# A graph layer on one Trainium2 core: one pair of edge groups summed on chip, windows projected for two groups at once, ranks made a pair ahead

## The chip, the cores and the metric

One core of one Trainium2 chip. The metric is the device time of one execution of the program, in microseconds (us).

## The reference, cut to what matters

The layer has 3125 nodes with 64 features and 53125 edges, sorted by `dst`. For each edge it makes a hidden vector of 128 from the node `dst` and the edge's 64 attributes, sums these by `src`, divides by the count, and runs two small dense layers per node.

```python
h = maximum(layernorm(x), 0)
msg = concatenate([h[dst], edge_attr])            # 53125 x 128
t = relu(msg @ W1a.T + b1a) @ W1b.T + b1b
agg = segment_sum(t, src) / maximum(counts, 1)
z = relu(concatenate([h, agg]) @ W2a.T + b2a) @ W2b.T + b2b
out = x + concatenate([z, h]) @ Wr.T + br
```

## The kernel before, in words

**Groups, pairs and buckets.** The edges are padded to 52 groups of 1024 (`NG`), that is 26 pairs, and each group is 8 tiles of 128 edges (`K`). Edges come in the order of `dst`, but must be summed by `src`. A node's bucket is `src` modulo 25, so there are 25 buckets of 125 nodes. The kernel sorts the hidden vectors into buckets by writing them to DRAM (`slots_dram`) with indirect DMAs, reads the buckets back, and sums each with one-hot matmuls. The 26 pairs are cut into five phases of 8, 8, 5, 3 and 2 pairs (`PAIRS`). A phase's region holds `C` = 6, 6, 4, 3 and 2 tiles of 128 slots per bucket.

**Per pair, VectorE (DVE).** `ranks_a` compares the bucket of each of the pair's 2048 edges with 26 numbers and scans the result. Two small matmuls on TensorE (`ranks_before`, `ranks_on`, both on rows of `bank` 6) carry the counts over partitions and pairs. `ranks_b` adds them up, and writes the slot numbers (`pos_i`) and a mark for the node (`pay[..., MARK]`). `onehot(g)` compares the destinations `dstb` with a window of 64 nodes for each 256 edges, and writes the upper half of `eo`.

**Per group, TensorE (PE).** `project_windows(g)` multiplies four windows of 64 nodes with the first weights (L823). ScalarE copies the result to `pw` (`copy_window`, L720). `hidden(g)` runs 8 tiles of 128 edges against `eo` (L857); the one-hot rows pick the node's projection, the other rows are the edge attributes. A matmul in float32 shows as two in the trace. `relu(g)` on ScalarE (L728) writes `pay`, a ring of four groups (`PB`).

**Per group, GpSimd (POOL).** Eight indirect DMAs (L377) scatter the group's rows to `slots_dram`. Both `relu(g)` and `ranks_b` wait for the scatters of group g - 4 to have landed.

**Rounds.** A round loads up to 12 tiles of a phase's buckets into `rows`, a ring of four. DVE makes 12 one-hots (`hots`, L489), TensorE sums (`sum_round`, L873), DVE adds the result to `sums` (`take`, L500 and L503). A list written out ahead (`after`, `TILES_A_GROUP` = 20) says after which group each round comes: rounds of 12 tiles, one a group, stand after groups 17 to 28 (phase 0), 33 to 44 (phase 1) and 45 to 51 (phase 2). Eleven more come behind the last group (`left_over`), and the nine rounds of the last phase, 6 tiles each, are the tail, with the node's dense layers between them. Between groups 7 and 15 TensorE also makes the parts of the output that need only `h`: `h_part` (L884, and its bias L885), and `z_part` (L894), which ScalarE copies to `zh` (L766).

**Order.** Each engine works its instructions off in the order of the program. On TensorE a pair is: `ranks_before(i)`, then for each group `project_windows(g + 1)`, `hidden(g)`, after the first `ranks_on(i)`, and the rounds of `after[g]`. On DVE it is `ranks_a(i)`, both `onehot`, `ranks_b(i)`, then for each round `hots(r)` and `take(r - 1)`. The queue of SyncE (SP) brings `dstb`, edges, clears of the next phase's region, and rounds, in one order.

Of the kernel before, what the change touches and what calls it, by code (L numbers as in the profile page):

```python
# [7 lines left out]
def gnn_layer(nc, x_chunks, x, src_cols, dst, dst_blocks, dst_cols, edges_T, w_early, w_late, out):  # L8
# [3 lines left out]
    N, D = x.shape  # L12
    HID = 128
# [8 lines left out]
    LEAD = 24  # L22
# [3 lines left out]
    def window(j):  # L26
        return min(max(STEP * j + j // CARRY - LEAD, 0), N - WS)

# [4 lines left out]
    PAIRS = [8, 8, 5, 3, 2]  # L33
    NPH = len(PAIRS)
    STARTS = [sum(PAIRS[:ph]) for ph in range(NPH + 1)]
    assert STARTS[-1] == NP

    def expected(ph):
        edges = min(E_REAL, STARTS[ph + 1] * 2 * GE) - STARTS[ph] * 2 * GE
        return edges / NB  # L40
# [14 lines left out]
    EB, DB, WB, PB = 3, 3, 2, 4  # L55

    TPR = 12
    rounds = []
    for ph in range(NPH):
        m = min(3, TPR // C[ph])  # L60
        for b0 in range(0, NB, m):
            rounds.append((ph, b0, min(m, NB - b0)))
    first_round = [min(r for r, v in enumerate(rounds) if v[0] == ph) for ph in range(NPH)] + [len(rounds)]
    NT0 = first_round[NPH - 1]
    RR = 4
    TILES_A_GROUP = 20

    after = [[] for _ in range(NG)]
    waiting = list(range(NT0))
    for g in range(NG):  # L70
        tiles = 0
        while waiting:
            ph, b0, m = rounds[waiting[0]]
            if g < 2 * STARTS[ph + 1] + 1 or tiles + m * C[ph] > TILES_A_GROUP:
                break
            tiles += m * C[ph]
            after[g].append(waiting.pop(0))
    left_over = waiting

    with ExitStack() as ctx:  # L80
# [12 lines left out]
        marks = sb("marks", [128, BN])  # L93
        bucket_row = sb("bucket_row", [128, NQ])
# [6 lines left out]
        wl = sb("wl", [128, 712])  # L101
# [4 lines left out]
        bias_row = sb("bias_row", [1, D])  # L106
        w1b, w2a_r, w2a_h, w2b = (wl[0:D, k * 128:(k + 1) * 128] for k in range(4))
        wrz, wrh = wl[0:D, 512:512 + D], wl[0:D, 576:576 + D]
        b2a, b1b, b2b = wl[:, 640:641], wl[0:D, 641:642], wl[0:D, 642:643]
        br = wl[0:1, 648:648 + D]  # L110

        xs = sb("xs", [BN, NB, D])
        xc = sb("xc", [BN, NB, D])
        h = sb("h", [BN, NB, D])
        stat = sb("stat", [BN, 4, NB])
        hT = sb("hT", [D + 1, N])
        pst = sb("pst", [BN, NB, HID])
# [3 lines left out]
        starts = sb("starts", [WS, 13 * CARRY])  # L121
        lane = sb("lane", [WS, NW])
# [15 lines left out]
        pos = sb("pos", [128, 3, PK])  # L138
        pos_i = sb("pos_i", [128, PB, K], i32)
        region_fill = sb("region_fill", [1, NQ])  # L140

        dstb = sb("dstb", [WS, DB, GE], i32)
# [4 lines left out]
        oh2 = sb("oh2", [128, 2, TPR, BN])  # L147
# [911 lines left out]
```

## Time and profile before

| What | Value |
|---|---|
| Time, median of 3 runs | 739.84 us (738.78 to 742.45) |
| The profiled execution: its time | 743.48 us |
| The profiled execution: its span | 741.8 us |
| Mean granted TensorE clock | 0.721 |
| Scatter instructions on POOL | 416, the first at 15.96 us, the last ends at 681 us |

The profile shows one execution; its own time lies 1.7 us over its span and 3.6 us over the median of the runs. A profile's busy time says how much an engine worked, the idle time before a group of instructions what it waited for. A wait that is put down to "remote" ended by something that the profile has no instruction for.

### The profile page before, as it was taken

Reading aid. Unit: us, or ns where it says so; the run is one execution under the profiler, and the core shown is the slowest. Engines: PE = TensorE matmul, PEld = TensorE weight load, DVE = VectorE, ACT = ScalarE, POOL = GpSimd, SP = SyncE. Lnnn points to the kernel's source line nnn. Section 1 sums busy time; section 2 is a strip of 40 time slices with the busy share of each in tenths; the row PEclk is TensorE's granted clock in tenths of the full one; section 3 lists DMA queues with packets and bytes.
Section 4 is the critical chain, followed back from the end, with each engine's and each line's share of the span. In section 5 each row is a group of like instructions: output and inputs, shape, how many; then the busy total and the mean of one; then the engine's idle time right before and its main releaser. Section 6 shows DMA issues by size and latency. Waiting matters only on the chain.

```text
span 741.8 us, 8332 instructions
## 1 busy us (share of the span) xinstructions
PE 468.1 (63%) x2606; PEld 399.7 (54%) x2606; DVE 348.2 (47%) x1241; ACT 103.4 (14%) x152; POOL 417.1 (56%) x442
## 2 busy tenths in 40 slices
PE   5466449989335756664755357376465565864986
PEld 5355337767234746564745246365365455764864
DVE  7384013345214726454634163446265266723896
ACT  2222011203010101110111101011011011110012
POOL 3766745567575575565657576565565565655000
PEclk9656556666556777685966568595697697977998
DMA  8935234424146557457424467376474363634741
GB/s 228 329 105 161 88 98 145 127 88 121 60 131 193 172 154 240 131 175 234 147 73 144 132 227 238 116 216 204 133 249 146 122 201 118 221 105 135 222 122 46
DMA packets 54904, 116.79 MB, mean 157 GB/s; under 512 B 9748, under 2 KB 31229, under 8 KB 54858
## 3 DMA queue, kind: packets, MB, share of 16 engines
q1 hardware_dynamic: 41545, 85.61, 38.0%
q0 software_dynamic: 13312, 30.63, 13.0%
q8 instruction: 22, 0.36, 0.2%
q14 instruction: 25, 0.20, 0.1%
HBM read 68.66 MB, written 47.60 MB: 157 GB/s over the span
## 4 chain that ended last, share of the span: by engine, by line
PE 29%; another core or an unknown queue 26%; DVE 19%; issue 18%; SPq 3%; DMA 3%; ACT 1%; DVEq 0%; ACTq 0%
PE bank L873 13%; PE bank L857 7%; DVE oh L489 7%; PE bank L823 3%; DVE eo L479 3%; PE bank L884 2%; PE bank L885 2%; DMA dstb<-in_dst 2%; DMA rows<-slots_dram 1%; DVE pos L463 1%; DVE incl L453 1%; PE bank L962 1%; DVE slot_t L462 1%; DVE slot_t L460 1%
## 5 line engine op out<-in xcount | busy, mean ns | idle before, releaser
L377 POOL DMA_INDIRECT slots_dram<-pay,pos_i x416 | 412.8, 992 | 263.1 <-issue 128.8
L873 PE MATMUL bank<-rows,oh 128*125 128x129 f32 x1050 | 164.9, 322 | 91.4 <-issue 54.3
L857 PE MATMUL bank<-pw,eo 128*128 128x128 f32 x832 | 164.9, 349 | 77.9 <-issue 76.9
L873 PEld LDWEIGHTS bank<-rows,oh 128*125 128x125 f32 x1050 | 155.4, 233 | 99.7 <-issue 58.9
L857 PEld LDWEIGHTS bank<-pw,eo 128*128 128x128 f32 x832 | 140.9, 250 | 99.4 <-issue 99.2
L489 DVE TENSOR_SCALAR oh<-marks,rows 128x125 f32<-128x125 f32 x525 | 109.1, 294 | 48.6 <-DMA rows<-slots_dram 32.6
L823 PE MATMUL bank<-we_in,hT 65*64 65x128 f32 x416 | 73.8, 328 | 35.2 <-issue 33.7
L823 PEld LDWEIGHTS bank<-we_in,hT 65*64 65x64 f32 x416 | 56.6, 165 | 48.7 <-issue 45.7
L720 ACT COPY pw<-bank 64x512 f32<-64x512 f32 x52 | 30.0, 577 | 352.8 <-remote 275.1
L728 ACT ACTIVATE pay<-bank 128x1024 f32<-128x1024 f32 x52 | 53.1, 1022 | 161.7 <-remote 122.3
L479 DVE TENSOR_SCALAR eo<-dstb,lane 64x256 f32<-64x256 int32 x208 | 64.1, 373 | 7.8 <-issue 7.8
L460 DVE TENSOR_TENSOR slot_t<-incl,bank 128x416 f32<-128x416 f32 x26 | 15.1, 582 | 90.8 <-remote 72.5
L503 DVE TENSOR_TENSOR sums<-sums,bank 125x387 f32<-125x387 f32 (+2 forms) x31 | 14.7, 475 | 88.8 <-remote 79.0
L548 DVE TENSOR_TENSOR xr<-xr,bank 125x448 f32<-125x448 f32 (+1 forms) x4 | 2.3, 571 | 73.9 <-PE bank L885 50.2
L453 DVE TENSOR_TENSOR_SCAN incl<-restart,eq 128x416 f32<-128x416 f32 x26 | 26.8, 1029 | 0.9
L500 DVE COPY sums<-bank 125x258 f32<-125x258 f32 (+1 forms) x13 | 5.3, 408 | 43.0 <-remote 37.7
L884 PE MATMUL bank<-wl,hT 64*125 64x64 f32 x50 | 17.9, 456 | 8.9 <-ACT bias_row L736 8.9
L463 DVE TENSOR_REDUCE pos<-slot_t 128x16 f32<-128x416 f32 x26 | 22.2, 853 | 0.9
L843 PE MATMUL bank<-rowcnt,not_below 128*128 128x26 bf16 x26 | 5.1, 197 | 25.0 <-issue 25.0
L884 PEld LDWEIGHTS bank<-wl,hT 64*125 64x125 f32 x50 | 13.4, 316 | 13.0 <-ACT bias_row L736 10.3
L843 PEld LDWEIGHTS bank<-rowcnt,not_below 128*128 128x128 bf16 x26 | 3.0, 117 | 26.9 <-issue 26.6
L885 PE MATMUL bank<-bias_row,ones_row 1*125 1x64 f32 x50 | 16.1, 419 | 0.0
(128 smaller groups left out, 222.6 us busy)
## 6 DMA issues: line engine op xcount, KB each, us to landing
rows<-slots_dram SPq DMA_DIRECT2D x32, 864.0 KB
dstb<-in_dst SPq DMA_DIRECT2D x52, 256.0 KB
eo<-in_edges_T SPq DMA_DIRECT2D x52, 256.0 KB
slots_dram<-pay,pos_i POOLq DMA_INDIRECT x416
slots_dram<-zeros SPq DMA_DIRECT2D x6, 864.0 KB
rows<-slots_dram SPq DMA_DIRECT2D x8, 648.0 KB
slots_dram<-zeros SPq DMA_DIRECT2D x6, 756.0 KB
rows<-slots_dram SPq DMA_DIRECT2D x10, 432.0 KB
```

The lines of the kernel that those rows point to most:

```text
L377: pool.indirect_dma_start(out=slots_dram[:, :], out_offset=bass.IndirectOffsetOnAxis(ap=pos_i[:, u, k:k + 1], axis=0), in_=pay[:, u, k, :] ...
L453: link(V.tensor_tensor_scan(incl[:].rearrange(flat), restart[:].rearrange(flat), eq[:].rearrange(flat), 0.0, ALU.mult, ALU.add))
L463: link(V.tensor_reduce(pos[:, 0, :], slot_t[:].rearrange("p b k -> p k b"), axis=AX.X, op=ALU.add))
L479: V.tensor_scalar(eo[0:WS, g % EB, a * HB:(a + 1) * HB], dstb[:, g % DB, a * HB:(a + 1) * HB], lane[:, j:j + 1], None, ALU.is_equal).then_ ...
L489: last = V.tensor_scalar(oh2[:, r % 2, t, :], marks[:], rows[:, r % RR, t, MARK:SW], None, ALU.is_equal)
L720: A.copy(pw[0:WS, g % WB, :, :], bank[0:WS, 7, :].rearrange("p (k h) -> p k h", h=HID)).then_inc(S["pc"], 1)
L728: A.activation(pay[:, u, :, 0:HID], bank[:, b:b + 2, :].rearrange("p b (k h) -> p (b k) h", h=HID), ACT.Relu).then_inc(S["rl"], 1)
L823: last = T.matmul(bank[0:WS, 7, k * HID:(k + 1) * HID], hT[:, n0:n0 + WS], we_in[0:D + 1, :], start=True, stop=True, skip_group_check=True)
L857: last = T.matmul(bank[:, 2 * (g % 2) + k // 4, (k % 4) * HID:(k % 4 + 1) * HID], eo[:, u, k * 128:(k + 1) * 128], pw[:, g % WB, a, :], st ...
L873: last = T.matmul(bank[0:BN, 4 + r % 2, v * SW:(v + 1) * SW], oh2[:, r % 2, n, :], rows[:, r % RR, n, 0:SW], start=(t == 0), stop=(t == C[ ...
L884: T.matmul(o_b, hT_bucket[:, b0 + v, :], wrh, start=True, stop=False, skip_group_check=True)
L885: last = T.matmul(o_b, ones_row[:, 0:BN], bias_row[:], start=False, stop=True, skip_group_check=True)
```

## The change

1. **One pair is summed on chip.** Pair 2 (groups 4 and 5, `DENSE_PAIRS`) is not ranked and not scattered. Its relu goes to a tile of its own (`dense`), and each of the 25 buckets is summed from it in a round of its own: 16 one-hots of 128 x 125 on DVE (`firsts` against `dense_at`), 16 matmuls (32 in the trace), one add to `sums`.
2. **Phases** become 8, 8, 5, 3 and 1 pairs of the 25 that are scattered, so the tail's rounds have 3 tiles and not 6.
3. **Rounds by a new list.** From group 7 on, each group gets up to about 28 tiles: rounds of sums first (two of 12 tiles a group), then at most one dense round, then node rounds (`check`, `h`, `z`). The list comes out as: one dense round and two node rounds after groups 7 to 13; one dense round after 14 to 18, 26 to 34 and 41 to 43; two rounds of sums after 19 to 24, 35 to 40 and 45 to 48 (groups 25, 41 and 49 take the odd last ones); three of 9 tiles after 51. Six are left behind the last group. `h` and `z` rounds share the banks 4 and 5 with the sums, and are added up by DVE (`take`); the bias is now a row of the weights, so its matmuls are gone.
4. **Projection by pairs.** `project_windows(i)` has four matmuls for two groups, each with 128 nodes (the two halves of the partitions), and the second group of a pair uses the lower half of `eo` and `pw`. `copy_window` runs two groups ahead.
5. **Ranks a pair ahead.** `ranks_a(j + 1)` and `ranks_before(j + 1)` come in the middle of the pair before; in the pair itself DVE does `ranks_b` first and the two `onehot` after it.
6. **Scatters** are issued without a bounds check; `ranks_b` takes the minimum with a row number beyond the region in the instruction that converts to integers.
7. Smaller ones: every `sums` add is an add onto zeros; stores of `out` come as 112 and 13 partitions; `dstb` has four half buffers.

```diff
-    PAIRS = [8, 8, 5, 3, 2]
+    DENSE_PAIRS = [2]
+    DK = 2 * K
+    PAIRS = [8, 8, 5, 3, 1]
...
+    ROUNDS_FROM, A_GROUP, LEFT = 7, 28, {"sum": 10, "dense": 16, "h": 4, "z": 4, "check": 0}
+    for g in range(ROUNDS_FROM, NG):
+        room = A_GROUP
+        for queue in queues:
+            while queue and room >= LEFT[queue[0][0]]:
+                kind, ph = queue[0][:2]
+                if kind == "sum" and g < FIRST_GROUP[ph + 1] + 1:
+                    break
+                room -= matmuls(queue[0])
+                after[g].append(len(rounds))
+                rounds.append(queue.pop(0))
+                if kind == "dense":
+                    break
...
-            for g in range(NG):
-                u = g % PB
+            for n, g in enumerate(SCATTER_GROUPS):
+                u = n % PB
...
-                                            in_=pay[:, u, k, :], in_offset=None, bounds_check=SLOTS - 1, oob_is_err=False
-                                            ).then_inc(s_sc[u], 16)
+                                            in_=pay[:, u, k, :], in_offset=None, bounds_check=None).then_inc(s_sc[u], 16)
...
-                    V.tensor_copy(pos_i[:, u, :], pos[:, 2, (g % 2) * K:(g % 2 + 1) * K]).then_inc(S["pos"], 1)
+                    V.tensor_tensor(pos_i[:, u, :], pos[:, 2, v * K:(v + 1) * K], beyond[:, u, :], ALU.min).then_inc(S["pos"], 1)
...
+                if kind == "dense":
+                    dve.wait_ge(S["dr"], ph + 1)
+                    for t in range(DK):
+                        last = V.tensor_scalar(oh2[:, r % 2, t, :], firsts[:], dense_at[:, ph, b0, t:t + 1], None, ALU.is_equal)
+                    last.then_inc(S["ohd"], 1)
+                    return
...
+            ranks_a(0)
             for i in range(NP):
-                ranks_a(i)
+                j = SCATTER_PAIRS.index(i) if i in SCATTER_PAIRS else None
+                if j is None:
+                    dense_places(DENSE_PAIRS.index(i))
+                elif j:
+                    ranks_b(j)
                 onehot(2 * i)
...
+                for r in after[2 * i]:
+                    hots(r)
+                    if r >= 1:
+                        take(r - 1)
+                if j is not None and j + 1 < len(SCATTER_PAIRS):
+                    ranks_a(j + 1)
+                for r in after[2 * i + 1]:
+                    hots(r)
+                    if r >= 1:
+                        take(r - 1)
...
-                for k in range(KW):
-                    n0 = window(KW * g + k)
-                    last = T.matmul(bank[0:WS, 7, k * HID:(k + 1) * HID], hT[:, n0:n0 + WS], we_in[0:D + 1, :], start=True, stop=True,
+                for c in range(KW):
+                    n0 = PAD_L + window(i, c)
+                    last = T.matmul(bank[:, 7, c * HID:(c + 1) * HID], hT_all[:, n0:n0 + 2 * WS], we_in[0:D + 1, :], start=True, stop=True,
                                     skip_group_check=True)
...
+                elif kind == "dense":
+                    pe.wait_ge(S["ohd"], dense_no[r] + 1)
+                    for t in range(DK):
+                        last = T.matmul(o[0:BN, 0:SW], oh2[:, r % 2, t, :], dense[:, 2 * ph + t // K, t % K, :],
+                                        start=(t == 0), stop=(t == DK - 1), skip_group_check=True)
...
+                    hidden(g)
+                    if g % 2 == 0 and 0 < i < NP - 1:
+                        project_windows(i + 1)
+                    if g % 2 == 0 and j is not None:
+                        ranks_on(j)
+                    if g % 2 == 1 and j is not None and j + 1 < len(SCATTER_PAIRS):
+                        if j + 1 in STARTS:
+                            ranks_from(STARTS.index(j + 1))
+                        ranks_before(j + 1)
```

## Rows read from the trace of the kernel before

**Rows 1.** The page: share of the engines, and the chain that ended last, by engine.

```profile
PE 468.1 (63%) x2606; PEld 399.7 (54%) x2606; DVE 348.2 (47%) x1241; ACT 103.4 (14%) x152; POOL 417.1 (56%) x442
...
PE 29%; another core or an unknown queue 26%; DVE 19%; issue 18%; SPq 3%; DMA 3%; ACT 1%; DVEq 0%; ACTq 0%
```

**Rows 2.** Groups by form: count | busy us, mean ns of one | idle before, releaser.

```profile
L377 POOL DMA_INDIRECT slots_dram<-pay,pos_i x416 | 412.8, 992 | 263.1 <-issue 128.8 <-ACT pay L728 126.9 <-DVE pos_i L471 7.4
L873 PE MATMUL bank<-rows,oh 128*125 128x129 f32 x1050 | 164.9, 322 | 91.4 <-issue 54.3 <-DVE oh L489 36.5
L489 DVE TENSOR_SCALAR oh<-marks,rows 128x125 f32<-128x125 f32 x525 | 109.1, 294 | 48.6 <-DMA rows<-slots_dram 32.6 <-issue 15.8
L823 PE MATMUL bank<-we_in,hT 65*64 65x128 f32 x416 | 73.8, 328 | 35.2 <-issue 33.7 <-ACT pw L720 0.8 <-ACT hT L714 0.5
L885 PE MATMUL bank<-bias_row,ones_row 1*125 1x64 f32 x50 | 16.1, 419 | 0.0
L460 DVE TENSOR_TENSOR slot_t<-incl,bank 128x416 f32<-128x416 f32 x26 | 15.1, 582 | 90.8 <-remote 72.5 <-PE bank L839 15.5 <-issue 2.7
L503 DVE TENSOR_TENSOR sums<-sums,bank 125x129 f32<-125x129 f32 x3 | 0.9, 285 | 3.3 <-remote 3.3
```

**Rows 3.** Timeline of POOL: start us, us, instruction, idle time before it.

```profile
513.33 0.97 POOL L377 DMA_INDIRECT slots_dram<-pay,pos_i  x1 [4.73 <-ACT pay L728]
514.60 0.97 POOL L377 DMA_INDIRECT slots_dram<-pay,pos_i  x1 [0.30 <-issue]
...
540.41 0.97 POOL L377 DMA_INDIRECT slots_dram<-pay,pos_i  x1 [6.66 <-ACT pay L728]
```

**Rows 4.** Windows of TensorE: us, busy (matmuls), granted clock, DMA share, GB/s.

```profile
511.50:524.50 13.00, 11.94 (x70) 0.71 0.70 216
524.50:536.40 11.90, 3.35 (x8) 0.55 0.48 149
537.00:551.00 14.00, 11.54 (x89) 0.91 0.69 204
```

**Rows 5.** Timeline, 519 to 539 us, all engines.

```profile
519.55 2.90 PE L873 MATMUL bank<-rows,oh 128*125 128x129 f32 x24 [0.22 <-issue]
...
521.98 1.02 ACT L728 ACTIVATE pay<-bank 128x1024 f32<-128x1024 f32 x1 [5.57 <-remote]
...
536.44 1.78 PEld L857 LDWEIGHTS bank<-pw,eo 128*128 128x128 f32 x8 [1.11 <-issue]
...
536.59 0.42 DVE L503 TENSOR_TENSOR sums<-sums,bank 125x258 f32<-125x258 f32 x1 [14.01 <-remote]
```

**Rows 6.** Windows of stages: us, busy (count) of each engine, clock, DMA share, GB/s.

```profile
118.77:243.06 124.29, 85.35 (x349) 65.46 (x348) 40.46 (x124) 18.96 (x26) 79.15 (x81) 0.64 0.43 129
243.06:387.34 144.28, 92.76 (x559) 82.59 (x559) 71.37 (x261) 17.29 (x22) 87.00 (x89) 0.74 0.53 164
387.34:449.04 61.70, 31.96 (x175) 29.10 (x175) 24.60 (x92) 7.79 (x10) 39.71 (x41) 0.62 0.52 163
449.04:540.41 91.37, 53.75 (x327) 47.44 (x326) 40.38 (x149) 11.01 (x14) 55.64 (x56) 0.72 0.60 183
540.41:621.52 81.11, 48.82 (x307) 42.05 (x306) 38.57 (x147) 9.61 (x12) 47.85 (x49) 0.79 0.54 168
```

**Rows 7.** Timeline of the rounds left over and of the tail.

```profile
690.54 1.83 DVE L489 TENSOR_SCALAR oh<-marks,rows 128x125 f32<-128x125 f32 x9
692.75 1.83 DVE L489 TENSOR_SCALAR oh<-marks,rows 128x125 f32<-128x125 f32 x9
...
717.54 1.24 DVE L489 TENSOR_SCALAR oh<-marks,rows 128x125 f32<-128x125 f32 x6
721.16 1.25 DVE L489 TENSOR_SCALAR oh<-marks,rows 128x125 f32<-128x125 f32 x6
```

**Rows 8.** Timeline: a scatter beside twelve one-hots.

```profile
291.19 2.62 DVE L489 TENSOR_SCALAR oh<-marks,rows 128x125 f32<-128x125 f32 x12 [1.83 <-issue]
292.73 1.03 POOL L377 DMA_INDIRECT slots_dram<-pay,pos_i  x1 [0.31 <-issue]
```

More of the change, by code:

```diff
@@ L78, in gnn_layer, with matmuls @@
-    left_over = waiting
+            sum_rounds.append(("sum", ph, b0, min(m, NB - b0)))
+    tail_rounds = [v for v in sum_rounds if v[1] == NPH - 1]
+    dense_rounds = [("dense", e, b, 1) for e in range(len(DENSE_PAIRS)) for b in range(NB)]
+    node_rounds = [("check", 0, 0, 0)]
+    node_rounds += [("h", 0, b, min(H_BUCKETS, NB - b)) for b in range(0, NB, H_BUCKETS)]
+    node_rounds += [("z", 0, b, min(Z_BUCKETS, NB - b)) for b in range(0, NB, Z_BUCKETS)]
+    def matmuls(v):
+        kind, ph, b0, m = v
+        return m * C[ph] if kind == "sum" else DK if kind == "dense" else 2 * m
@@ new lines, in gnn_layer @@
+    assert not queues[1] and not queues[2]
+    left_over = list(range(len(rounds), len(rounds) + len(queues[0])))
+    rounds += queues[0] + tail_rounds
+    NT0 = len(rounds) - len(tail_rounds)
+    sum_no = {r: n for n, r in enumerate(r for r, v in enumerate(rounds) if v[0] == "sum")}
+    round_of = {n: r for r, n in sum_no.items()}
+    dense_no = {r: n for n, r in enumerate(r for r, v in enumerate(rounds) if v[0] == "dense")}
+    first_round = [min(r for r, v in enumerate(rounds) if v[0] == "sum" and v[1] == ph) for ph in range(NPH)]
@@ L80, in gnn_layer, with last_touch @@
+    def last_touch(r):
+        kind, ph, b0, m = rounds[r]
+        return max([q for q in range(r) if rounds[q][0] in ("sum", "dense") and rounds[q][2] < b0 + m and b0 < rounds[q][2] + rounds[q][3]],
+                   default=None)
     with ExitStack() as ctx:
@@ L208, in round_tiles @@
         def round_tiles(r):
-            ph, b0, m = rounds[r]
-            return rows[:, r % RR, 0:m * C[ph], :]
+            kind, ph, b0, m = rounds[r]
+            return rows[:, sum_no[r] % RR, 0:m * C[ph], :]
         def scatters_of(u, g):
@@ L484, in hots @@
-                n = m * C[ph]
-                dve.wait_ge(s_rows[r % RR], loads_of_ring(r))
+                kind, ph, b0, m = rounds[r]
+                if kind not in ("sum", "dense"):
+                    return
                 if r >= 2:
                     dve.wait_ge(S["ag"], r - 1)
-                for t in range(n):
-                    last = V.tensor_scalar(oh2[:, r % 2, t, :], marks[:], rows[:, r % RR, t, MARK:SW], None, ALU.is_equal)
+                if kind == "dense":
[3 more added lines that the diff above has]
+                    last.then_inc(S["ohd"], 1)
+                    return
@@ L490, in hots @@
+                dve.wait_ge(s_rows[sum_no[r] % RR], loads_of_ring(r))
+                for t in range(m * C[ph]):
+                    last = V.tensor_scalar(oh2[:, r % 2, t, :], marks[:], rows[:, sum_no[r] % RR, t, MARK:SW], None, ALU.is_equal)
                 last.then_inc(S["oh2"], 1)
             def summed(r):
-                ph, b0, m = rounds[r]
+                kind, ph, b0, m = rounds[r]
                 return bank[0:BN, 4 + r % 2, 0:m * SW].rearrange("p (v w) -> p v w", w=SW)
             def take(r):
-                ph, b0, m = rounds[r]
+                kind, ph, b0, m = rounds[r]
@@ L749, in _ @@
             evacuate_hT(1)
+            copy_window(2)
             copy_window(3)
```

368 lines of the change are left out of this document (182 added, 186 removed).

## The prediction

> **What bounds the kernel now.** I read the shares of the engines and the chain first. No engine is full: TensorE 63%, POOL 56%, DVE 47% of the span, and a quarter of the chain is put down to a releaser that the profile can't name [rows 1]. So this is a kernel of waits. The groups of instructions say whose: POOL's 416 scatters are 413 us of work and 263 us of idle time; 129 us of that is the 0.30 us between any two scatters, 127 us is waiting for the relu [rows 2]. POOL's timeline gives the pattern. A scatter takes 0.97 us and the next one starts 1.28 us after it, so a group of eight costs 10.2 us; two groups go out in one burst of 20.4 us, then POOL stands still for 4.7 to 6.7 us until the next relu [rows 3]. Bursts and gaps make up the whole stretch from 16 to 681 us, and 61 us of left-over rounds and tail follow.
>
> The windows of TensorE say why the relu is late. In the first 13 us around a burst it starts 70 matmuls, in the next 12 us eight, though nothing that the program makes it wait for is missing; once POOL has stopped, it does 89 in 14 us [rows 4]. The timeline shows the same for its signals: the round at 519.55 is done by 522.5, but DVE's add, which waits for it, starts at 536.59, with TensorE's return to full speed at 536.44, some 3 us after the burst's last scatter [rows 5]. I call this the hold: late in a burst TensorE crawls and its signals are held, until the scatters have landed. What the hold is I can't say from this trace; that it costs a gap of about 5 us a burst is what counts.
>
> Last, the pace by stage. With no rounds or only node parts a group takes 124.29 / 10 = 12.4 us and 61.70 / 5 = 12.3 us; with one round of 12 tiles a group it takes 91.37 / 7 = 13.1 us and 81.11 / 6 = 13.5 us [rows 6]; the two take 172.48 us for 13 groups, 13.3 us each. Groups are the scatters in brackets by eight. So a round of 12 tiles (24 matmuls, 12 one-hots, one add) costs about 0.9 us a group where its own work is far more: it is mostly, but not all, hidden beside the scatters.
>
> **The change, part by part,** against the profiled execution (span 741.8 us, time 743.5 us).
>
> *Two groups fewer scattered.* 16 x 1.28 = 20.4 us, and with them one gap of some 5 us: -25 us. POOL can use it only if group 6 is ready when group 3 is out. TensorE has three groups' hidden matmuls to make in that time and no rounds yet, so I add no loss.
>
> *Work that comes in.* The dense pair is 25 rounds of 16: 400 one-hots at 109.1 / 525 = 0.208 us is 83 us of DVE, and 800 matmuls at 164.9 / 1050 = 0.157 us is 126 us of TensorE [rows 2]; 25 adds of 0.285 us are 7 us more. Going out are half of the projection (208 matmuls at 0.177 us, 37 us), the bias (16 us) and 25 tiles of the tail. TensorE goes to some 468 + 126 - 37 - 16 - 8 = 533 us, DVE to some 435 us. Neither is full in sum, so the question is what the pace makes of it. A dense group has 32 - 4 = 28 more matmuls than an empty one, by the slope of 0.9 us for 24 this is 1.05 us; 24 groups (14 to 18, 26 to 34, 42 to 44, and 7 to 13 with the node rounds, for which I take 0.2 more each) run at 13.4 to 13.6 us. A group with two rounds has 44 more: 1.65 us, 14.0 us; these are 18 (19 to 25, 35 to 41, 45 to 48). Three at the end take 13.2. Five scattered groups before the rounds take 12.4. The sum is 5 x 12.4 + 7 x 13.6 + 17 x 13.4 + 18 x 14.0 + 3 x 13.2 = 676 us, against 665 us before: +11 us, the 25 us saved already in it. The slope is from one round a group; for two it may be steeper. If nothing more than the light pace of 12.4 were paid, 620 us would do (-45); if all beyond the first 24 matmuls cost their own 0.157 us, a two-round group takes 12.4 + 0.9 + 3.1 = 16.4 us and a dense one 13.9: 43 us and 9 us more, 728 us (+63). I take the slope, since it is from the same instructions in the same loop.
>
> *Ranks a pair ahead.* DVE's first add in `ranks_b` waits 15.5 us in all for the small rank matmul behind a round on TensorE, and 72.5 us for held signals [rows 2]. With the matmul half a pair earlier the first goes: -15 us. The second is a wait that the hold sets and that moves to another instruction: 0. Bounds: 0, if POOL's gap is set by the hold alone, and -40. What the new order costs is that both `onehot` now stand behind `ranks_b`, whose first wait is for the landing of the scatters four groups back; for that I take nothing, since the landing is a burst old, and it is the place of my slower rival.
>
> *Scatters without a bounds check.* No row shows one. Above, the scatter stays at 0.97 us; below, nothing in the trace excludes that some of it goes: 0.1 us each would be 40 us in the bursts. The nearest row is the scatter itself, so I take 0. The minimum with `beyond` replaces a conversion of the same size: 0.
>
> *Tail.* Left-over rounds of 9 tiles run at 2.2 us each on DVE, tail rounds at 3.6 us, 1.25 of it for six one-hots [rows 7]. Three one-hots less in eight rounds is 5 us; behind group 51 there are 75 tiles in place of 103, three rounds, 7 us. Stores of `out` on more queues: 0. Together -12 us. Less on the path here is certain, as POOL is done.
>
> *Hidden.* `copy_window` two ahead, the node rounds taken by DVE and not ScalarE (seven adds), the clear of `sums`, the fourth half of `dstb`: beside the scatters, some 5 us of DVE if that cover were gone.
>
> **A rule weighed against the trace.** Each scatter beside one-hots takes 1.03 us and not 0.97 [rows 8]. The Trainium skill, "SBUF - State Buffer", section "SBUF: two separate sides", says that GpSimd can't write the descriptors of its DMAs while VectorE runs an instruction that takes both of its ports, such as a float32 copy within SBUF. By this rule 400 more one-hots could block POOL for all of their time. The trace does not bear it out: twelve one-hots in 2.62 us stretched a scatter by 0.06 us.
>
> **Sum.** 741.8 + 11 - 15 - 12 = 726 us of span, 727.5 us as the profile's own time; this profile lay 3.6 us over the median, so 724 us.
>
> **Rivals.**
> - *My forecast: the scatters' cadence stays at two groups a burst, with gaps a little longer.* 36%, 705 to 736 us.
> - *Longer bursts or cheaper scatters.* If the earlier ranks and projections let a third group into the burst, a gap falls on three groups and not two: 30.7 + 5 is 11.9 us a group, 12.5 before; 25 us. With 0.05 us less a scatter (20 us) the time is 724 - 25 - 20 = 680 us. For it: bursts of 24 scatters do occur where few rounds run. Against it: TensorE has more to do in each burst. 18%, 660 to 705 us.
> - *No change.* The slope and the tail alone: 741.8 + 11 - 12 = 741, that is 739 us, if the ranks were never on the path. 10%, 736 to 744 us.
> - *Slower: the even group comes late too.* Now the relu in the middle of a burst ends at 523.0 and POOL wants it at 523.8 [rows 5]; there is 1 us to spare. In the new order `ranks_b` (3 us) stands ahead of the one-hots that this group needs, and a second round ahead of its matmuls. Where that takes more than the 1 us, a burst holds one group, TensorE meets the hold with rounds unfinished, and the gap comes every 10 us. At 2 us more for each of 18 two-round groups and 1 us for each of 24 dense groups this is +60 us: 724 + 60 = 784 us. It decides from about a third of that on (20 us). For it: TensorE would have 533 us of work in some 740, and the hold leaves it 12 us in 25 at full speed. Against it: the clock. It was granted 0.91 in the busy window and 0.55 in the idle one, the higher of two levels (2.4 against 1.2 GHz), so a denser TensorE also runs faster. 33%, 744 to 800 us.
> - *The one-hots hold POOL up.* If each new one-hot blocked it for its 0.208 us: +83 us, 807 us. Rows 8 speak against it: 3%.
>
> **How the numbers follow.** Change and no change part at 0.5%, about 3.7 us, which is what three runs can tell. Faster is 36 + 18 = 54%, same 10%, slower 36%. The likeliest case is 724 us, its own range 705 to 736. For eight in ten I leave out the best tenth and the worst tenth: 678 to 788 us.
>
> **What the profile after would show.** The scatters: 400, and 1.28 us apart if the missing check is worth nothing. The gaps: some 24, each 5 to 7 us, and one scatter stage of 660 us (16 to about 676); the stage of sums after group 19 at 14.0 us a group and the dense stage at 13.4. The add at the head of `ranks_b` waits no longer for the rank matmul. TensorE busy near 533 us, DVE near 435 us, clock over 0.75. The tail takes 48 us from the last scatter. I am wrong if the two-round groups take over 15 us each (then the hold multiplies the work), if bursts of 8 scatters prevail, or if the scatters themselves take another time than 0.97 us.

## The result and the profile after

The changed kernel takes 760.9 us (median, 755.7 to 777.6), the kernel before beside it 740.3 us (736.2 to 743.4): a ratio of 1.025, 95% interval 1.021 to 1.028. The forecast was 724 us; the time went the other way. The profiled execution took 763.96 us, its span is 762.2 us, 20.4 us more than before. Four of the changed kernel's ten runs took 771 to 778 us at the same granted clock; the ratio is made without them.

Shares of the engines and the chain, on the page of the changed kernel; they answer to [rows 1].

```profile
PE 485.5 (64%) x3096; PEld 440.1 (58%) x3096; DVE 433.7 (57%) x1650; ACT 100.5 (13%) x145; POOL 399.6 (52%) x428
...
PE 35%; issue 23%; another core or an unknown queue 20%; DVE 18%; ACT 2%; DMA 1%; SPq 1%; DVEq 0%; ACTq 0%
```

TensorE is 17 us busier, VectorE 85 us, and neither is full. The groups by form (busy us, mean ns of one, idle time before them) answer to [rows 2].

```profile
L425 POOL DMA_INDIRECT slots_dram<-pay,pos_i x400 | 395.0, 987 | 299.7 <-ACT pay L807 178.1 <-issue 121.2 <-DVE pos_i L524 0.3
L936 PE MATMUL bank<-pw,eo 128*128 128x128 f32 x832 | 147.8, 334 | 95.5 <-issue 65.4 <-DVE eo L539 30.1
L959 PE MATMUL bank<-dense,oh 128*125 128x129 f32 x800 | 110.4, 297 | 18.2 <-issue 17.7
L510 DVE TENSOR_TENSOR slot_t<-incl,bank 128x416 f32<-128x416 f32 x25 | 14.6, 582 | 30.4 <-remote 30.1 <-PE bank L918 0.3
L571 DVE TENSOR_TENSOR sums<-sums,bank 125x129 f32<-125x129 f32 x29 | 8.3, 286 | 112.9 <-remote 88.0 <-PE bank L959 18.0 <-issue 6.9
```

POOL's wait for the relu is 178 us where it was 127. The wait at the head of `ranks_b` for the small rank matmul is gone (0.3 us, before 15.5), as the change wanted. But the wait for held signals stayed and moved: at `ranks_b` it fell from 72.5 to 30.1 us, at the add that takes a round out of PSUM it rose from 117 to 154 us (all its forms). And the hidden matmuls wait 30 us for their edge one-hots, a wait of 0.2 us in the kernel before.

Next the windows by stage, each from the first scatter of one stage to that of the next: us, busy time (count) of TensorE, its weight loads, VectorE, ScalarE and POOL, the granted clock, DMA share, GB/s. The last but one ends with the last scatter, the last is what follows it. They answer to [rows 6].

```profile
16.38:83.88 67.50, 34.02 (x211) 30.96 (x210) 37.70 (x109) 19.05 (x32) 40.76 (x40) 0.72 0.65 189
83.88:194.45 110.57, 74.39 (x410) 62.74 (x411) 56.90 (x213) 10.68 (x14) 55.56 (x56) 0.78 0.31 93
194.45:262.28 67.83, 46.73 (x301) 42.61 (x300) 36.36 (x144) 8.46 (x11) 39.23 (x40) 0.75 0.44 135
262.28:359.56 97.28, 67.10 (x456) 62.40 (x455) 63.32 (x253) 11.00 (x14) 54.77 (x57) 0.81 0.57 176
359.56:473.57 114.01, 74.87 (x481) 69.53 (x481) 60.58 (x243) 14.44 (x18) 71.59 (x72) 0.76 0.41 123
473.57:574.35 100.78, 68.15 (x475) 63.71 (x475) 62.79 (x254) 10.93 (x14) 55.10 (x56) 0.82 0.66 204
574.35:608.30 33.95, 19.17 (x130) 17.81 (x130) 16.33 (x62) 5.00 (x7) 23.58 (x25) 0.80 0.47 143
608.30:670.00 61.70, 40.58 (x282) 38.60 (x281) 35.36 (x139) 6.30 (x8) 31.19 (x33) 0.83 0.56 173
670.00:700.22 30.22, 12.98 (x69) 12.60 (x69) 8.68 (x36) 2.05 (x2) 23.21 (x24) 0.67 0.42 145
700.22:762.20 61.98, 38.73 (x258) 31.30 (x258) 42.65 (x166) 7.78 (x18) 0.00 (x1) 0.86 0.31 92
```

So five groups at 13.5 us, the seven with dense and node rounds at 15.8, five dense at 13.6, the three two-round stages at 13.9, 14.4 and 15.4, the dense stages between them at 12.7 and 11.3 (the last of these three groups has no round), the last three groups at 10.1. The scatters end at 700.2 us and 62 us follow.

Six gaps between scatters are over 9 us, 9.6 to 13.2 us (none was before). The timeline of one shows how they come about; it answers to [rows 3] and [rows 5].

```profile
477.95 0.27 PE L952 MATMUL bank<-rows,oh 128*125 128x129 f32 x1 [0.88 <-issue]
...
479.38 0.27 PE L952 MATMUL bank<-rows,oh 128*125 128x129 f32 x1 [1.16 <-issue]
...
482.51 0.96 POOL L425 DMA_INDIRECT slots_dram<-pay,pos_i  x1 [0.30 <-issue]
...
486.56 0.42 DVE L571 TENSOR_TENSOR sums<-sums,bank 125x258 f32<-125x258 f32 x1 [12.58 <-remote]
486.90 0.58 DVE L510 TENSOR_TENSOR slot_t<-incl,bank 128x416 f32<-128x416 f32 x1
...
489.74 2.31 DVE L539 TENSOR_SCALAR eo<-dstb,lane 64x256 f32<-64x256 int32 x8
490.19 3.49 PEld L936 LDWEIGHTS bank<-pw,eo 128*128 128x128 f32 x16 [3.43 <-issue]
...
494.01 1.02 ACT L807 ACTIVATE pay<-bank 128x1024 f32<-128x1024 f32 x1 [26.07 <-PE bank L936]
...
495.80 0.96 POOL L425 DMA_INDIRECT slots_dram<-pay,pos_i  x1 [12.33 <-ACT pay L807]
```

From 477 on TensorE makes one matmul record in 1.4 to 2.1 us: the hold. The add stands still for 12.58 us and is let go 3 us after the last scatter has ended. Only then come `ranks_b` (2.8 us), the edge one-hots, the hidden matmuls, the relu, one after the other, while POOL does nothing. Four of the six long gaps look like this one; the one that ends at 73.76 us follows the dense pair, and in the one that ends at 292.00 us `ranks_b` takes no part. Of the 50 groups 15 now go out alone, with POOL idle for over 2 us ahead of them and behind them; before it was 5 of 52. The account of the scatter stage closes with that: 665 us before, less 20 us for 16 scatters, less 5 us for a shorter scatter (13 ns by the median), and 43 us more of gaps make 683 us; measured are 684.

### The profile page after: what moved, and what is told of

Read it like the earlier page. It is cut to its first block, busy times and chain, and to the rows that moved or that the text cites. A ratio compares the mean times of both kernels' runs of the same rounds, so it can differ in the third digit from the quotient of the medians.

```text
span 762.2 us, 9369 instructions
## 1 busy us (share of the span) xinstructions
PE 485.5 (64%) x3096; PEld 440.1 (58%) x3096; DVE 433.7 (57%) x1650; ACT 100.5 (13%) x145; POOL 399.6 (52%) x428
## 4 chain that ended last, share of the span: by engine, by line
PE 35%; issue 23%; another core or an unknown queue 20%; DVE 18%; ACT 2%; DMA 1%; SPq 1%; DVEq 0%; ACTq 0%
PE bank L952 12%; PE bank L936 11%; PE bank L959 6%; DVE oh L551 4%; PE bank L902 3%; DVE oh L556 3%; DVE eo L539 2%; DVE pos L513 1%; DVE slot_t L512 1%; PE bank L963 1%; DVE slot_t L510 1%; PE bank L1033 1%; DVE incl L502 1%; PE bank L966 1%
## 5 line engine op out<-in xcount | busy, mean ns | idle before, releaser
L425 POOL DMA_INDIRECT slots_dram<-pay,pos_i x400 | 395.0, 987 | 299.7 <-ACT pay L807 178.1
L936 PE MATMUL bank<-pw,eo 128*128 128x128 f32 x832 | 147.8, 334 | 95.5 <-issue 65.4
L952 PE MATMUL bank<-rows,oh 128*125 128x129 f32 x1000 | 149.0, 307 | 86.8 <-issue 62.9
L952 PEld LDWEIGHTS bank<-rows,oh 128*125 128x125 f32 x1000 | 137.7, 217 | 96.5 <-issue 95.5
L571 DVE TENSOR_TENSOR sums<-sums,bank 125x129 f32<-125x129 f32 (+2 forms) x69 | 27.2, 394 | 201.0 <-remote 153.9
L959 PE MATMUL bank<-dense,oh 128*125 128x129 f32 x800 | 110.4, 297 | 18.2 <-issue 17.7
L556 DVE TENSOR_SCALAR oh<-marks,rows 128x125 f32<-128x125 f32 x500 | 102.8, 288 | 27.5 <-DMA rows<-slots_dram 26.7
L959 PEld LDWEIGHTS bank<-dense,oh 128*125 128x125 f32 x800 | 103.8, 207 | 22.7 <-issue 22.1
L551 DVE TENSOR_SCALAR oh<-firsts,dense_at 128x125 f32<-128x125 f32 x400 | 81.1, 289 | 0.7 <-issue 0.3
L902 PE MATMUL bank<-we_in,hT 65*128 65x128 f32 x208 | 39.8, 353 | 3.1 <-issue 2.4
L902 PEld LDWEIGHTS bank<-we_in,hT 65*128 65x128 f32 x208 | 37.7, 270 | 4.9 <-issue 4.9
L794 ACT COPY pw<-bank 64x512 f32<-64x512 f32 x52 | 30.1, 578 | 25.0 <-PE bank L902 8.9
L510 DVE TENSOR_TENSOR slot_t<-incl,bank 128x416 f32<-128x416 f32 x25 | 14.6, 582 | 30.4 <-remote 30.1
L963 PEld LDWEIGHTS bank<-wl,hT 65*125 65x125 f32 x50 | 12.0, 329 | 15.5 <-DVE sums L571 15.5
```

The source lines that it names most:

```text
L425: pool.indirect_dma_start(out=slots_dram[:, :], out_offset=bass.IndirectOffsetOnAxis(ap=pos_i[:, u, k:k + 1], axis=0), in_=pay[:, u, k, :] ...
L551: last = V.tensor_scalar(oh2[:, r % 2, t, :], firsts[:], dense_at[:, ph, b0, t:t + 1], None, ALU.is_equal)
L556: last = V.tensor_scalar(oh2[:, r % 2, t, :], marks[:], rows[:, sum_no[r] % RR, t, MARK:SW], None, ALU.is_equal)
L794: A.copy(pw[p, g % WB, :, :], bank[p, 7, :].rearrange("p (k h) -> p k h", h=HID)).then_inc(S["pc"], 1)
L902: last = T.matmul(bank[:, 7, c * HID:(c + 1) * HID], hT_all[:, n0:n0 + 2 * WS], we_in[0:D + 1, :], start=True, stop=True, skip_group_check ...
L936: last = T.matmul(bank[:, 2 * (g % 2) + k // 4, (k % 4) * HID:(k % 4 + 1) * HID], eo[:, u, k * 128:(k + 1) * 128], pw[:, g % WB, a, :], st ...
```

## The experiments

The kernel before took 729 to 741 us on the chips used, so each time is given as a ratio to the kernel before on the same chip, with its 95% interval; where there is none, the quotient of the medians. A profile is of one execution, which need not be the middle one. "Gaps" are all of POOL's idle times over 0.7 us between scatters, added up from the trace: 135 us in the kernel before, 178 us in the changed one. The count of TensorE is that of its matmul records; a float32 matmul of the program is two of them.

**Only the order of VectorE's work.** e1 puts the edge one-hots of a pair back ahead of `ranks_b`; e2 makes them a pair ahead, one group's before each group's rounds.

```
-                elif j:
-                    ranks_b(j)
                 onehot(2 * i)
...
                 onehot(2 * i + 1)
+                if j:
+                    ranks_b(j)
```

> One edit to the changed kernel: both edge one-hots of a pair stand ahead of ranks_b on VectorE again, not behind it. Theory A (the order of VectorE's work after a held take costs the six gaps of 10 to 13 us and most of the short bursts): the wait of the hidden matmuls for the edge one-hots (30 us) falls below 10 us, gaps over 9 us nearly vanish, time 725 to 740 us. Rival B (the added rounds fill TensorE and keep it in the held state, whatever VectorE's order): time stays within 755 to 765 us, bursts of eight remain.

> One edit to the changed kernel: the edge one-hots are made a pair ahead, each before a group's sum rounds, so that no take held by TensorE's late signals stands between them and the matmuls that need them. Theory A: 720 to 735 us, lower than with the one-hots only put ahead of ranks_b, since the held take is passed too. Rival B: 755 to 765 us; TensorE itself, not its one-hots, is late.

e1: 750.1 us, 1.015 (1.006 to 1.025). The wait for the edge one-hots falls to 7.6 us as theory A had it, the gaps are 158 us with three over 9 us, but the time lies between the two theories, and 16 groups still go out alone. The profile is of the fastest of its executions (739 to 756 us). e2: 760.5 us, 1.028 (1.019 to 1.036): the wait is down to 0.4 us and nothing is gained (here too the profile is of the fastest execution, 744.5 us; the others took 755 to 766). The one-hots that stand in the way of the hidden matmuls are then in the way of the sums (`oh L556` holds TensorE for 53.9 us, 20.8 in the changed kernel). The order is worth 1% at most; theory A fell as the main cause.

**Without the dense pair.** e3 sets `dense_rounds = []`: the two unscattered groups are then missing from the sums. e4 scatters all 26 pairs (`DENSE_PAIRS = []`, `PAIRS = [8, 8, 5, 3, 2]`) and keeps the rest of the change.

> The 25 rounds that sum the unscattered pair are left out of the changed kernel (so 2 of 52 groups are missing from the sums); 400 one-hots on VectorE, 800 matmuls and 25 adds go. Theory A (order of VectorE's work): the rounds of scattered tiles come two a group as before, so some gaps of 10 us and more remain; 735 to 750 us. Rival B (the dense rounds are the cost): 700 to 720 us, that is at or below the kernel before minus the 25 us of two groups less.

> The changed kernel with no pair summed on chip: all 52 groups are scattered, the rest of the change stands (pair-wise projection, ranks a pair ahead, two sum rounds a group, no bounds check). Theory A (order of VectorE's work): still slower than before, 750 to 770 us. Rival B (the dense pair is the cost): 725 to 740 us, at or under the kernel before.

e3: 726.8 us, 0.981. e4: 733.1 us, 0.989, with three gaps over 9 us. By these quotients the 25 dense rounds cost 4.4%, 33 us, and the rest of the change gains about 1%. e4 came as rival B had it; e3 came between the ranges of the two theories, nearer to B's. What two groups less on POOL gain is not settled by the pair: the executions of e3 took 713 to 737 us, those of e4 726 to 744, and the two differ in one thing more. The list of rounds leaves six rounds behind the last group in e3, as in the changed kernel, and none in e4.

**Which part of a dense round costs.** e7 makes one matmul of 16 and keeps all one-hots and adds; e5 makes 8 of 258 columns, so the same columns with half of the instructions. Both leave this pair's sums incomplete.

```
-                    for t in range(DK):
-                        last = T.matmul(o[0:BN, 0:SW], oh2[:, r % 2, t, :], dense[:, 2 * ph + t // K, t % K, :],
+                    for t in range(0, DK, 2):
+                        last = T.matmul(o[0:BN, 0:2 * SW].rearrange("p (k w) -> p k w", w=SW), oh2[:, r % 2, t, :],
+                                        dense[:, 2 * ph + t // K, t % K:t % K + 2, :],
```

> Changed kernel; each dense round is 8 matmuls of 258 columns in place of 16 of 129 (the second half of the columns is thrown away and only every second one-hot is used, so these sums are wrong; all 16 one-hots are still made). TensorE streams the same columns with 400 instructions pairs fewer. Theory C (TensorE runs freely only for some 85 matmuls from the start of a burst of scatters, whatever they take, and its signals are held after that): 735 to 748 us, more bursts of 16. Theory D (TensorE's busy time counts): 755 to 765 us, as the changed kernel. Theory E (VectorE's 81 us of dense one-hots are the cost): 755 to 765 us too.

> Changed kernel with one matmul in place of 16 in each dense round (the pair's sums are wrong); the 400 one-hots and 25 adds stay. Theories C and D (TensorE): most of the cost of the dense rounds goes, 725 to 735 us, as without these rounds at all (727). Theory E (VectorE's one-hots are the cost): 750 to 762 us.

e7: 729.2 us, 0.978 (0.966 to 0.990), as without the rounds at all; beside the 1.025 of the changed kernel this interval puts the price of the dense matmuls at 3.5 to 6%. The one-hots, 81 us of VectorE, cost nothing that shows. In e7's profile 10 groups go out alone and the gaps are 138 us. Four gaps of over 9 us remain in it, and six in e3's, so the long gaps are not the work of the dense rounds alone. e5: 732.0 us, 0.983 (0.973 to 0.992). Its groups by form:

```profile
L959 PE MATMUL bank<-dense,oh 128*125 128x258 f32 x400 | 125.0, 471 | 42.5 <-issue 38.7 <-DVE sums L571 3.6
```

400 records of 125.0 us in place of 800 of 110.4 us: TensorE has more busy time in these rounds and the kernel is 4% faster than the changed one. Theory C gave 735 to 748 us; the gain was larger still. The granted clock does not explain it: it was 0.786 in e5, 0.722 in e7 and 0.791 in the changed kernel. In all these kernels each matmul record has a weight load of its own, so which of the two counts is not separated.

**Number against time, in the kernel before.** Extra matmuls stand ahead of each group's hidden ones, in the bank that these overwrite.

```
+                for _ in range(16):    # f3; f1: 32 times 128x1, f2: 8 times 128x128, f4: 2 times 128x512
+                    T.matmul(bank[0:1, 2 * (g % 2), 0:1], ident[:, 0:1], ident[:, 0:1], start=True, stop=True, skip_group_check=True)
```

> The kernel before with 32 extra matmuls of one column ahead of each group's hidden matmuls (their result is overwritten). Some 2 to 3 us of TensorE a group, 32 more matmuls a group. Theory C (the count decides when TensorE's signals are held): bursts of one group prevail, over 770 us. Theory D (busy time decides): about what 8 matmuls of 128 columns cost, under 755 us.

> The kernel before with 8 extra matmuls of 128 columns ahead of each group's hidden matmuls (their result is overwritten): 8 x 0.16 = 1.3 us of TensorE a group, 8 more matmuls a group. Theory C: 742 to 755 us, clearly less than with 32 of one column. Theory D: the same as with 32 of one column.

> The kernel before with 16 extra matmuls of one row of output and one column (weights of one column) ahead of each group's hidden matmuls; their result is overwritten. They are 32 records of TensorE a group, each expected under 0.08 us, some 2 us a group. Theory C (the number of TensorE's instructions since the burst of scatters began decides when its signals are held): each burst reaches the hold 32 to 64 records of work earlier, bursts of eight become many, over 765 us. Theory D (TensorE's time decides): 740 to 752 us, as with two wide matmuls.

> The kernel before with 2 extra matmuls of 512 columns ahead of each group's hidden matmuls; their result is overwritten. They are 4 records a group and about the same 2 us of TensorE as the 16 small ones. Theory C: within 1% of the kernel before, 735 to 750 us. Theory D: the same time as with the 16 small ones, whatever that is.

f1 took 1120.0 us, 1.509, but tells nothing here: with 128 columns of weights each, its weight loads came to 608 us and TensorE was the bound. f2 took 791.0 us, 1.068 (1.060 to 1.075), more than both theories gave; f3 797.1 us, 1.087 (1.076 to 1.098); f4 747.9 us, 1.016 (1.009 to 1.023). The groups by form of their extra matmuls, in f3, f2 and f4:

```profile
L854 PE MATMUL bank<-ident 128*1 128x1 f32 x1664 | 56.9, 163 | 49.2 <-issue 48.9
```

```profile
L854 PE MATMUL bank<-ident 128*128 128x128 f32 x832 | 150.4, 329 | 63.6 <-issue 62.5
```

```profile
L854 PE MATMUL bank<-ident 128*128 128x512 f32 x208 | 129.5, 744 | 11.3 <-issue 10.9
```

57 us of TensorE in 1664 records cost 61 us, 150 us in 832 records 50 us, but 130 us in 208 records only 12 us. The clean pair is f2 and f4: nearly the same time of TensorE at nearly the same granted clock (0.782 and 0.801), a quarter of the records, a quarter of the cost, 60 and 59 ns a record. f3's records, with weights of one column and at a clock of 0.700, cost 37 ns each; so the number is not all of it, and why theirs is less no run shows. Windows of one burst of f3, which begins at 502.44 us:

```profile
504.00:508.00 4.00, 3.91 (x55) 3.27 (x54) 3.53 (x9) 0.58 (x1) 3.09 (x4) 0.96 0.81 270
508.00:513.90 5.90, 3.27 (x13) 2.82 (x14) 1.10 (x4) 0.00 (x0) 3.65 (x4) 0.76 0.20 65
```

TensorE is into the hold before the sixth scatter, 60 records and 5.6 us after the first; in the burst of the kernel before that begins at 513.33 us it was after 59 records in 9 us. These two agree, but no fixed number comes out of the traces: over 25 bursts of the kernel before, 62 to 137 records (71 in the middle) have been started when the first thing that waits for a held signal is let go, and in the run k1 below TensorE stands still after 48. So the part of theory C that gives a count of some 85 is not borne out. Theory D (time alone) is out by e5 and by f2 against f4. In f3, 32 of the groups go out alone.

**Fewer matmuls a burst.** g1 is e4 with the order of e1; g2 is e4 with `A_GROUP` 20 in place of 28, so one sum round a group and not two; g3 has both.

> All 52 groups scattered (no pair summed on chip), and the edge one-hots of a pair ahead of ranks_b; two sum rounds a group. If the two gains add up (28 us from the first, 11 us from the second): 718 to 726 us. If the second is only a repair of what the dense rounds bring: 730 to 736 us.

> All 52 groups scattered, and at most 20 tiles a group in place of 28, so one sum round a group. Theory C (instructions of TensorE a burst): the three gaps of 11 to 13 us, which lie where two rounds a group run, go; 710 to 725 us. Theory D: the same work in all, 730 to 736 us.

> All 52 groups scattered, one sum round a group, and the edge one-hots ahead of ranks_b. If the order of VectorE's work still costs something where TensorE has few instructions: 712 to 720 us. If it only cost something beside two rounds a group: 720 to 727 us, as without this edit (723).

g1: 729.9 us, 0.990 (0.980 to 1.000). g2: 723.4 us, 0.984 (0.976 to 0.992), no gap over 9 us, gaps of 112 us in all (e4: 135); the same matmuls as e4 in another order. The scatter stage is 641 us in its profile and 664 us in e4's, but 66.1 us follow it and not 46.6: with 20 tiles a group the list leaves eleven rounds behind the last group, with 28 none. So most of what the order gains beside the scatters is lost behind them, and in the time g2 is only half a per cent from e4 and g1, which is not clear of the noise. g3: 714.3 us (712.9 to 715.9) beside 731.5 of before, 0.983 (0.971 to 0.995), gaps of 96 us. g3 is the fastest complete version here and beats both kernels. Whether e1's order adds to g2 stays open, as the ratios are the same though the gaps are 16 us shorter.

**Waiting for the landing.** POOL waits before each group until the scatters of the group before have landed, in the changed kernel (h1), the kernel before (k1) and in g3 (k2).

```
                 pool.wait_ge(S["rl"], g + 1)
+                if n:
+                    pool.wait_ge(s_sc[(n - 1) % PB], scatters_of((n - 1) % PB, n))
```

> The changed kernel, and POOL waits before each group until the eight scatters of the group before have landed, so every burst is one group long by force. If a landed burst gives TensorE its full speed back and the instructions are counted anew, every gap is about 3 us and none is over 9: 50 x 13.3 us + 16 + 60 = 741 us, 735 to 755. If the hold does not depend on landed scatters, the wait comes on top: 765 to 800 us.

> The kernel before, and POOL waits before each group until the eight scatters of the group before have landed. In the changed kernel this made the gap after a group 2.1 us; two groups are then 2 x (10.2 + 2.1) = 24.6 us, where a burst of 16 and its gap take 25.4: 26 x 0.8 = 20 us at most. Theory C with landing: 722 to 735 us beside 741 of before on the same chip. If the wait only helps where bursts are short already: 738 to 755 us.

> All 52 groups scattered, one sum round a group, edge one-hots ahead of ranks_b (714 us), and POOL waits before each group for the landing of the group before. Now a group takes 12.2 us there, with the wait 10.2 + 2.1 = 12.3 us at best: 712 to 722 us. If the wait removes every hold and with it gaps over 2.1 us, as it did in the changed kernel: 705 to 712 us.

h1: 722.1 us, 0.996 (0.989 to 1.002); one added wait takes about 3% from the changed kernel. No gap is over 9 us, the most frequent one is 2.1 us. VectorE's waits in h1 (us in all, times, longest):

```profile
DVE sums L573 <- remote: 43.4, 11, 6.0
```

154 us of held takes (in the changed kernel, all forms) are 43 us. So short bursts with a pause between them shorten what the hold costs. That the landing ends the hold is not shown by it, and k1 speaks against it. Around k1's burst from 474.38 to 484.44 us:

```profile
483.38 1.06 POOL L379 DMA_INDIRECT slots_dram<-pay,pos_i  x1 [0.30 <-issue]
...
485.21 4.57 PE L875 MATMUL bank<-rows,oh 128*125 128x129 f32 x24 [2.43 <-issue]
...
485.88 0.58 ACT L722 COPY pw<-bank 64x512 f32<-64x512 f32 x1 [10.48 <-remote]
...
490.11 0.97 POOL L379 DMA_INDIRECT slots_dram<-pay,pos_i  x1 [5.67 <-DMA slots_dram<-pay,pos_i]
```

TensorE starts again 0.8 us after the last scatter, and ScalarE, held for 10.5 us, is let go after 1.4 us, while these scatters land only 5.7 us after it. Here the hold ended with the burst on POOL, not with its landing.

And the wait has a price. k1: 765.2 us, 1.049 (1.045 to 1.053), and k2: 764.5 us, 1.049 (1.045 to 1.053), far above all that I expected. The timeline of k1 around its burst from 490.11 to 500.01 us, and windows of the same stretch:

```profile
499.04 0.97 POOL L379 DMA_INDIRECT slots_dram<-pay,pos_i  x1 [0.30 <-issue]
505.50 0.17 DVE L472 COPY pay<-mark 128x8 f32<-128x8 f32 x1 [12.84 <-DMA slots_dram<-pay,pos_i]
...
506.33 1.03 POOL L379 DMA_INDIRECT slots_dram<-pay,pos_i  x1 [6.31 <-DVE pos_i L473]
```

```profile
495.00:501.00 6.00, 0.00 (x0) 0.00 (x0) 0.00 (x0) 0.00 (x0) 3.89 (x4) 0.61 1.01 302
501.00:506.00 5.00, 0.00 (x0) 0.00 (x0) 0.50 (x4) 0.00 (x0) 0.00 (x0) 0.50 0.60 176
```

Here the scatters land 5.5 us after the last one was issued, not 2.1: the DMA engines are full (share 1.01, 302 GB/s) with SP's loads of rows, edges and destinations and the clearing of the next regions, which came all at once when the matmuls had freed their buffers. VectorE has run so far ahead that its `pay` buffer is the one that POOL has just scattered from; in all it waits 226.7 us in k1 for scatters to land, 22.1 us in h1, where it has 80 us more to do. (By the count of `pos_i` it is at group 39, whose buffer is that of group 35, the one just sent.) With VectorE the sum rounds wait, and TensorE stands idle for 15 us. (The Trainium skill, "Perfetto Trace Analysis", section "DMA Instruction — SWDGE (GPSIMD)", says that such an instruction's end in the profile is the end of descriptor generation and not of the data movement; these 5.5 us bear it out.)

**Two small terms, in g2.** h3 puts `bounds_check` back on each scatter; h4 makes each projection matmul twice, which restores the number of records that the pair-wise projection takes out.

> The kernel with all groups scattered and one sum round a group (723 us) with the bounds check back on each scatter. By the two traces a scatter costs 15 ns more with it: 416 x 0.015 = 6 us, 726 to 732 us. If the check costs nothing beside the gaps: 720 to 726 us.

> The kernel with all groups scattered and one sum round a group (723 us) with each projection matmul made twice, which gives TensorE back the 208 records that the pair-wise projection takes out. Theory C (records in a burst) and D (TensorE's time, 40 us) both say slower: 728 to 740 us. If the pair-wise projection is hidden anyway: 720 to 726 us.

h3: 721.4 us, 0.989 (0.982 to 0.995) beside g2's 0.984 (0.976 to 0.992). The mean scatter is 1002 ns and 987 ns without the check; in the time it does not show. h4: 724.5 us, 0.993 (0.988 to 0.998), 1% over g2 with overlapping intervals. C and D both gave 728 us and more, so a slowdown of their size did not come; whether there is a smaller one is not settled.

## Why the prediction was wrong

**The step that failed is the cadence**, "the scatters' cadence stays at two groups a burst". The table priced the matmuls beside the scatters by a slope read from stages in which bursts of two groups prevail. But the added matmul records broke the bursts up: 15 groups of 50 went out alone in place of 5 of 52, and POOL's gaps came to 178 us in place of 135. e7, without the dense matmuls, has 138 us of them. The sum was 726 us of span, measured are 762.2: with the 15 us for the ranks taken off, the scatter stage was put at 661 us and took 684, the tail was put at 48 us and took 62. By its own terms:

- *Scatter stage without the ranks, 676 us.* Measured are 684, so this table was only 8 us off, in part by luck, as its misses cancel. The two-round stages came at 13.9, 14.4 and 15.4 us (forecast 14.0), the last of them past the 15 us that the text had named as a sign of being wrong. The groups with dense and node rounds took 15.8 and not 13.6 (+15 us), the first five 13.5 and not 12.4 (+5 us): there three groups' hidden matmuls stand between two scattered groups, where "I add no loss" was said, and a gap of 11 us stands in the trace. The later dense stages (12.7 and 11.3) and the last three groups (10.1) took less than forecast and gave most of it back; the table had priced group 44 as a dense one, which has no round.
- *Ranks a pair ahead, -15 us: nothing of it shows in the time.* The named wait went (15.5 to 0.3 us), and the stage is 8 us longer than the table without this term. My reading is that what lets POOL go on is the relu, which hangs on TensorE's signals, and that a VectorE wait inside the held stretch is not on the path; I had said this of the other wait there ("a wait that the hold sets and that moves to another instruction: 0"). This is argued: no run puts the ranks back by themselves, and in g2, which has them a pair ahead and one round a group, the stage is 24 us shorter than before. The new order cost something too: e1 puts it at 1% at most.
- *Tail, -12 us: this step failed as well.* 62 us follow the last scatter where 48 were forecast. In the changed kernel the last burst is 24 scatters long, and six rounds of nine tiles are left when its hold ends, as the timeline shows:

```profile
699.26 0.96 POOL L425 DMA_INDIRECT slots_dram<-pay,pos_i  x1 [0.30 <-issue]
703.62 0.56 DVE L571 TENSOR_TENSOR sums<-sums,bank 125x387 f32<-125x387 f32 x1 [13.74 <-remote]
704.09 1.83 DVE L556 TENSOR_SCALAR oh<-marks,rows 128x125 f32<-128x125 f32 x9
```

  In h1 one is left, and its tail is 48.0 us. The forecast took three rounds off this path ("Less on the path here is certain, as POOL is done"); it did not ask how many rounds the hold would carry over to it.
- *What the dense rounds cost.* My table had 1.05 us for each of 24 dense groups, 25 us, and the measured price is some 33 us (e3). The size was nearly right, the reason was not named: I had the slope from rounds of one size, where number and time can't be told apart. The runs show that it is mostly the number. 400 records fewer at the same columns are worth 4% (e5), the 81 us of one-hots nothing (e7), and at about equal time four times the records cost four times as much (f2, f4). So TensorE's busy time could come out at 485 us, well under the 533 forecast, and the kernel be slower.
- *Two groups fewer scattered, -25 us: its size in the time is not settled.* e3 against e4 gives 6 us by the medians, but each spreads over more than that. The profiles show more: in e7, which scatters 400 times and has 25 dense matmuls, the last scatter ends at 664.1 us, in e4 with 416 at 680.5 us, 16 us later; but 62.3 us follow in e7 and 46.6 us in e4. So some 16 of the 25 us are in the stage of scatters, and in these two profiles they are lost behind it, where e7 has six rounds left by the list and e4 none.
- *The bounds check and the minimum, 0.* Near enough: 15 ns a scatter, not seen in the time.
- *The rivals.* The slower one had 33% and is the one that came, in kind: groups go out alone, the hold meets rounds unfinished. Its place was half right. `ranks_b` ahead of the one-hots shows in four of the six long gaps, yet e1 and e2 made the one-hots ahead of it and most of the loss stayed. Its price was too high (784 us), since the spacing of groups that go out alone is 13.4 us and the clock rose to 0.791. "One-hots hold POOL up" is out: 400 more of them, and the mean scatter is 987 ns in the changed kernel as in g2, which has none of them. That rule of the Trainium skill ("SBUF - State Buffer", "SBUF: two separate sides") is for instructions that take both ports; if these one-hots were such, the scatter should have gone up, and neither this trace nor e7 shows it.
- *The hold.* It was said to last "until the scatters have landed". k1 shows it end 1.4 us after the last scatter with the landing 4 us off. Nothing in the sum rests on it. Of the 89 matmuls in 14 us, which the text gave as TensorE's pace "once POOL has stopped", the window lies for three quarters in the next burst, which begins at 540.41 us; they too belong to the free part of a burst.
- *The signs named ahead.* Bursts of 8 became the most frequent (15, beside 13 of 16 scatters and 3 of 24), which the text had given as a sign of being wrong; VectorE at 434 us and a clock over 0.75 came as said.

## What to carry to other kernels

Where GpSimd sends bursts of indirect scatters, count the instructions that TensorE has to start beside them, not only their microseconds: fewer and wider matmuls gained here (e5), the same ones spread evenly over the bursts made the stage shorter (g2), and adding more took back what was taken off POOL. When rounds are spread, look at what is left behind the last burst. A wait that vanishes from an engine off the path need not give anything; ask first what lets the bound engine go on. A wait for the landing of a transfer helps only while that landing is quick; check what bulk loads it will meet (h1 against k1).

## What the runs showed of the hardware

- In a burst of indirect scatters TensorE at first runs at full pace, then makes one matmul record in 1.4 to 2.1 us (the changed kernel from 477 us on), and most of what waits for its signals gets them 1 to 4 us after the last scatter has ended. What brings it on goes mostly by the number of records: 60 ns of the kernel's time a record in f2 and 59 in f4 at widths of 128 and 512 columns, 37 ns in f3. It is no fixed number (48 records in a burst of k1, 60 in one of f3). It ends with the burst, before the scatters have landed (k1). The cause inside the chip is open: no run here separates instruction supply from the delivery of semaphores.
- POOL gets on after the landing of eight scatters 2.2 us after the last record where the DMA engines are nearly free (k1, share 0.10), and VectorE 5.5 us after it where they were full just before (k1, share 1.01).
- A matmul record of one row, one column of weights and one column took 34 ns of TensorE's busy time (56.9 us / 1664).
